# A new order of the first stage of a fused two-layer attention kernel: stacks in other PSUM banks, values turned in one go, binarized blocks between the first maxima

## The chip, the cores and the metric

The kernel runs as one launch on the 8 cores of one Trainium2 chip. Cores 0 to 3 are one die, 4 to 7 the other. All cores run the same program on their own half of a sequence; none talks to another. The time of an execution is the device time of the slowest core, in microseconds (us).

## What is computed

x has shape 4 x 1024 x 256. With xn = layernorm(x), layer 0 adds two branches to x:

```
q, k, v = xn @ wq.T + bq, xn @ wk.T + bk, xn @ wv.T + bv   # 16 heads, 4 kv heads, head size 16
q, k = rope(q), rope(k)                                    # t * cos + rotated(t) * sin
attention = softmax(causal(q @ k.T) / 4) @ v @ wo.T + bo
bw = sign(weight) * mean(|weight|) per row                 # "binarized"
x1 = x + attention + (xn @ bw.T + bias)
```

Layer 1 adds a gated mean with a SwiGLU projection, and a gelu-gated MLP with 4-bit weights. The change doesn't touch it.

## The kernel before

Each core takes one of the four sequences and one half of its rows as its own (512, chunk 1, `OWN`); chunk 0 is always the first 512 rows. The program has three blocks: `phase_a1` (the first stage: layernorm, projections, rope, the binarized branch, the first maxima), `phase_a2` (attention) and `phase_b` (layer 1). Inside a block each engine has a hand-written list of work; semaphores order them, and every engine takes its list strictly in order. A block begins when all engines are through the one before.

The first stage, for c in chunks 0 and 1:

- DVE `statistics`, POOL `norm_scales` (L206, L208), DVE `normalise` (L480) give xn, in one buffer for both chunks.
- PE `turn(c)` (L319) transposes xn into PSUM banks 0 and 1; ACT `x_hi` (L251) and DVE `x_lo` (L486) copy it out as a rounded part and a remainder.
- PE `project(c, js)` (L347): six output tiles j, one in each of the banks 2 to 7, each 6 matmuls of 512 columns (three products of parts, two halves of the contraction). Tile 0 holds k and v: v is copied by ACT `values` (L255).
- DVE `rotate(c, r)` for r = 0 (keys), 1, 2 (queries): three instructions (L499, L502, L507) that read banks 2+2r and 3+2r and write `qf`. ACT `hi_part` (L268) rounds `qf` to `qh`; POOL `lo_part` (L213) gives the remainder `ql`.
- PE `stack(c, r)` (L374): 8 matmuls on 32 rows each that spread parts over 64-row heads, into four banks given by `STACK_BANKS`; ACT `copy_stack` (L281 keys, L278 queries) copies them to `ks` or `qs` in two instructions of two banks each.
- PE `turn_values(c)` (L403), ACT `values_by_key` (L261) give `vv`.
- ACT `magnitudes`, DVE `binarize` (L445 to L456) give the binarized weights; PE `turn_weights` (L328), ACT `binarized_hi` (L242), DVE `binarized_lo` (L461).
- PE `binarized(c, ts)`: for each pair of row tiles a bias matmul on 2 rows (L389) and 12 matmuls of 256 columns (L55 to L57), then DVE `add_binarized` (L511) adds the pair to x in `x1`.
- `first_maxima`: 8 units, of widths 128, 128, 256, 256, 384, 384, 512, 512; PE `unit_products` (L581, and L585 for the mask) into one of two pairs of banks, DVE `unit_maximum` (L596). They read chunk 0 alone. Unit i waits for the maximum of unit i-2.

The PE list before is:

```
turn(0); project(0, 0..5); stack(0,0); turn(1); stack(0,1); stack(0,2)
project(1, 0..3); turn_values(0); turn_weights(); project(1, 4..5)
binarized(0, 0..3); stack(1,0); stack(1,1); turn_values(1)
units 0..3; stack(1,2); units 4, 5; binarized(1, 0..1); units 6, 7; binarized(1, 2..3)
```

Because stack(0,0) is put in banks 0 to 3, turn(1), which needs banks 0 and 1, waits for its copy. stack(1,2) and the two halves of binarized(1) stand behind most of the maxima.

Of the kernel before, what the change touches and what calls it, by code (L numbers as in the profile page):

```python
# [26 lines left out]
P = 128  # L27
# [52 lines left out]
ONES_COLUMN = 6  # L80
STACK_BANKS = [[(0, 2), (4, 2), (6, 4)], [(0, 2), (4, 2), (4, 2)]]

# [22 lines left out]
def phase_a1(nc, x, w0, w_bin, bias_cols, bias_rows, rope, picks, prefix_in, kept):  # L105
    with ExitStack() as ctx:
# [46 lines left out]
        LN_SIGNALS = 2  # L153
        BANK_BIN = (0, 2)
        BANK_V = (6, 0)
        MAX_BANKS = (0, 6)

# [66 lines left out]
        def _(act):  # L224
# [32 lines left out]

            def values_by_key(c):
                act.wait_ge(vt_ready, c + 1)
                act.wait_ge(fixed, 7)  # L260
                nc.scalar.activation(vv[:, :, TC * c:TC * c + TC, 0:D].rearrange("p g t d -> p t g d"),  # L261
                                     ps[:, BANK_V[c], 0:TC * KV * D].rearrange("p (t g d) -> p t g d", g=KV, d=D),
                                     ACT.Copy).then_inc(vo_done, 1)
# [27 lines left out]
            magnitudes()  # L291
            copy_stack(0, 0)
            hi_part(0, 1)
            x_hi(1)
            copy_stack(0, 1)
            hi_part(0, 2)
            copy_stack(0, 2)
            values_by_key(0)
            binarized_hi()
            values(1)  # L300
            hi_part(1, 0)
            copy_stack(1, 0)
            hi_part(1, 1)
            copy_stack(1, 1)
            values_by_key(1)
            hi_part(1, 2)
            copy_stack(1, 2)

        @block.tensor
        def _(pe):  # L310
            def turn(c):
                if c:

                    pe.wait_ge(stack_copied, stacks_copied(0, 0))
                for k in range(KE):
                    for t in range(TC):
                        if k == 0:
                            pe.wait_ge(xn_done, c * TC + t + 1)
                        mm_ = nc.tensor.transpose(ps[:, k, t * P:t * P + P], xn[:, t, k * P:k * P + P], ident[:, :])  # L319
                    mm_.then_inc(xt_ready, 1)  # L320

            def turn_weights():

                pe.wait_ge(w_bw, 3 + 2 * KE)
                pe.wait_ge(xl_done, 2 * KE)
                for k in range(KE):
                    for o in range(KE):
                        mm_ = nc.tensor.transpose(ps[:, k, o * P:o * P + P], wt[:, o, k * P:k * P + P], ident[:, :])  # L328
                    mm_.then_inc(w_bt, 1)

            def project(c, js):
                for j in js:
                    w, cols = TILES[j]
                    if c and j == 0:
                        pe.wait_ge(stack_copied, stacks_copied(0, 1))
                    if c and j == 2:
                        pe.wait_ge(stack_copied, stacks_copied(0, 2))
                    if c and j == 4:
                        pe.wait_ge(vo_done, 1)

                    for i, (weights, rows) in enumerate(((wh, xh), (wl, xh), (wh, xl))):
                        if j == 0 and i:
                            pe.wait_ge(*((w_lo, 1), (xl_done, (c + 1) * KE))[i - 1])
                        for k in range(KE):
                            if (i, j) == (0, 0):
                                pe.wait_ge(xh_done, c * KE + k + 1)
                            mm_ = nc.tensor.matmul(ps[0:cols, BANK_P + j, :], weights[:, k, w:w + cols], rows[:, c, k, :],  # L347
                                                   start=(i, k) == (0, 0), stop=(i, k) == (2, KE - 1))
                    mm_.then_inc(proj_ready, 1)

            def stack(c, r):

                pe.wait_ge(ql_done, c * NR + r + 1)
                if (c, r) == (0, 0):
                    pe.wait_ge(pick_done, 1)
                    pe.wait_ge(xl_done, KE)
                    pe.wait_ge(v_done, 1)
                elif (c, r) == (0, 1):
                    pe.wait_ge(stack_copied, stacks_copied(0, 0))
                elif (c, r) == (0, 2):  # L360
                    pe.wait_ge(stack_copied, stacks_copied(0, 1) - 1)
                elif (c, r) == (1, 0):
                    pe.wait_ge(bin_added, 2)
                    pe.wait_ge(v_done, 2)
                elif (c, r) == (1, 1):
                    pe.wait_ge(stack_copied, stacks_copied(1, 0))
                else:
                    pe.wait_ge(stack_copied, stacks_copied(1, 1))
                for piece, part in enumerate((qh, ql)):
# [9 lines left out]
            def binarized(c, ts):  # L379
                for t in ts:  # L380
                    bank = BANK_BIN[c] + t // 2
                    if t % 2 == 0:
                        if t == 0:
                            pe.wait_ge(rows_in, 32)
                            if c:
                                pe.wait_ge(stack_copied, stacks_copied(1, 2))
                            else:
# [10 lines left out]

            def turn_values(c):
                pe.wait_ge(v_done, c + 1)  # L400
                pe.wait_ge(stack_copied, stacks_copied(0, 2) - 1 if c == 0 else stacks_copied(1, 0) - 1)
                for t in range(TC):
                    mm_ = nc.tensor.transpose(ps[:, BANK_V[c], t * KV * D:(t + 1) * KV * D], vt[KV * D:P, c, t * P:t * P + P],  # L403
                                              ident[KV * D:P, KV * D:P])
# [3 lines left out]
            turn(0)  # L408
            project(0, range(6))
            stack(0, 0)  # L410
            turn(1)
            stack(0, 1)
            stack(0, 2)
            project(1, range(4))
            turn_values(0)
            turn_weights()
            project(1, range(4, 6))
            binarized(0, range(TC))
            stack(1, 0)
            stack(1, 1)  # L420
            turn_values(1)
            for i, u, scores in first_maxima():
                if i >= 2:
                    pe.wait_ge(max_done, i - 1)
                else:
                    pe.wait_ge(*((vo_done, 2), (rope_done, NC * 3 * NR))[i])
                unit_products(nc, kept, scores, 0, u).then_inc(max_ready, 1)
                if i == 3:
                    stack(1, 2)
                if i == 5:  # L430
                    binarized(1, range(0, 2))
                if i == 7:
                    binarized(1, range(2, 4))

        @block.vector
        def _(dve):
# [4 lines left out]
            def binarize():  # L441
# [11 lines left out]
                dve.wait_ge(w_bw, 2 * KE + 2)  # L453
                nc.vector.tensor_tensor(wt[:, :, :], wt[:, :, :], wb[:, :, :], ALU.add).then_inc(w_bw, 1)
                dve.wait_ge(w_hi, 2)
                nc.vector.tensor_tensor(wol[:, :, :], raw[:, :, W_O:W_ALL0], f32(woh[:, :, :]), ALU.subtract).then_inc(w_lo, 1)  # L456
# [69 lines left out]
            binarize()  # L526
            rotate(1, 0)
            binarized_lo()
            rotate(1, 1)
            for h in range(2):  # L530
                add_binarized(0, h)
            rotate(1, 2)
            for i, u, scores in first_maxima():
# [1144 lines left out]
```

## Time and profile before

| | us |
|---|---|
| median of 3 runs | 385.86 (384.1 to 389.5) |
| the profiled execution | 386.74 |
| its span on the slowest core, core 2 | 385.0 |
| spans of the eight cores | 371.9 to 385.0 |
| PE / DVE / ACT / POOL busy, core 2 | 335.9 / 248.4 / 189.0 / 142.5 |

The span runs from the first to the last instruction of a core; the profiled execution's own time is 1.7 us above it. Times below count from the start of the span. A busy PE is one with a matmul in flight, at whichever clock it is granted.

### The profile page before, as it was taken

How to read it: one execution, taken by the hardware profiler on the slowest of the kernel's cores; microseconds unless marked ns; L12 is line 12 of the kernel's file. 1: busy time of each engine (PE TensorE's matmuls, PEld its weight loads, DVE VectorE, ACT ScalarE, POOL GpSimd, SP SyncE). 2: the span in 40 equal slices, each digit the busy share in tenths (PEclk: the TensorE clock that was granted, in tenths of full speed). 3: DMA queues.
4: the chain of work that ended last, by engine and by line, in shares of the span. 5: the costliest groups of instructions: out<-in, count | busy, mean ns of one | idle time of the engine just before them, and what ended most of it. 6: DMA issues, size and time to landing. Idle time of an engine off the chain costs nothing. (4 is left out here: it accounts for less than half of the span.)

```text
span 385.0 us, 4895 instructions; the slowest of 8 cores (371.9 to 385.0 us)
## 1 busy us (share of the span) xinstructions
PE 335.9 (87%) x1846; PEld 212.1 (55%) x1846; DVE 248.4 (65%) x326; ACT 189.0 (49%) x342; POOL 142.5 (37%) x125
## 2 busy tenths in 40 slices
PE   0975948979999999999999885899699986999996
PEld 0643633634444434343444352688586865788885
DVE  3873424355774787879453698689976999951112
ACT  1544224004233686868795763456238953354331
POOL 3121111000111615045341277348916575575621
PEclk9986975555555599999999998699989999899999
DMA  7500000050000001020221020303321240001001
GB/s 205 184 0 2 1 0 0 2 138 0 1 2 1 2 1 57 0 57 1 58 62 50 1 56 0 94 19 89 75 57 55 56 109 0 0 2 54 2 1 54
DMA packets 9967, 14.87 MB, mean 39 GB/s; under 512 B 2356, under 2 KB 5176, under 8 KB 9944
## 3 DMA queue, kind: packets, MB, share of 16 engines
q1 hardware_dynamic: 9944, 14.57, 14.1%
q8 instruction: 14, 0.23, 0.2%
q14 instruction: 9, 0.07, 0.1%
HBM read 13.97 MB, written 0.52 MB: 38 GB/s over the span
## 5 line engine op out<-in xcount | busy, mean ns | idle before, releaser
L596 DVE TENSOR_REDUCE kept_mx<-t_ps 128x2 f32<-128x1024 f32 x64 | 62.7, 1019 | 20.8 <-PE t_ps L581 17.5
L984 ACT ACTIVATE t_pr<-t_ps 128x512 f32<-128x512 f32 (+3 forms) x128 | 48.9, 438 | 49.5 <-PE t_ps L1067 48.8
L1067 PE MATMUL t_ps<-kept_qs,kept_ks 64*128 64x512 f32 (+3 forms) x192 | 62.4, 448 | 5.5 <-ACT t_pr L984 2.5
L948 POOL TENSOR_SCALAR_AFFINE_SELECT t_pr<-t_pr 128x512 f32<-128x512 f32 x32 | 21.5, 672 | 110.4 <-ACT t_pr L984 110.4
L581 PE MATMUL t_ps<-kept_ks,kept_qs 64*128 64x512 f32 (+3 forms) x176 | 52.1, 495 | 1.2 <-DVE kept_mx L596 1.0
L1067 PEld LDWEIGHTS t_ps<-kept_qs,kept_ks 64*128 64x128 f32 x192 | 31.4, 212 | 33.8 <-ACT t_pr L984 17.3
L1045 PE MATMUL t_ps<-t_pr,kept_vv 128*32 128x512 f32 (+3 forms) x384 | 45.8, 553 | 1.3 <-POOL t_pr L948 1.3
L1265 POOL TENSOR_TENSOR b_fl<-b_gg,b_fh 128x512 fp32r<-128x512 f32 x23 | 34.2, 1489 | 31.8 <-ACT b_fh L1318 31.6
L981 ACT ACTIVATE t_pr<-t_ps,kept_prefix 128x512 f32<-128x512 f32 x64 | 39.3, 693 | 8.9 <-PE t_ps L1067 8.7
L581 PEld LDWEIGHTS t_ps<-kept_ks,kept_qs 64*128 64x128 f32 x176 | 26.1, 231 | 26.1 <-DVE kept_mx L596 16.1
L1497 DVE TENSOR_TENSOR b_gg<-b_ps,b_gg 128x512 f32<-128x512 f32 x24 | 16.3, 678 | 36.7 <-ACT b_gg L1311 36.7
L596 DVE TENSOR_REDUCE kept_mm<-t_ps 128x2 f32<-128x256 f32 (+3 forms) x24 | 19.6, 825 | 22.0 <-PE t_ps L585 21.7
L55 PE MATMUL b_ps<-early_more,kept_qs 128*128 128x512 f32 x56 | 25.2, 449 | 6.7 <-DVE b_gg L1497 3.9
L1318 ACT ACTIVATE b_fh<-b_gg 128x512 fp32r<-128x512 f32 x24 | 15.1, 629 | 19.8 <-DVE b_gg L1497 19.6
L1311 ACT ACTIVATE b_gg<-b_ps 128x512 f32<-128x512 f32 x24 | 14.2, 592 | 21.3 <-PE b_ps L57 21.3
L57 PE MATMUL b_ps<-early_more,kept_qs 128*128 128x512 f32 x56 | 24.0, 428 | 0.0
L56 PE MATMUL b_ps<-early_more,kept_qs 128*128 128x512 f32 x56 | 23.8, 425 | 0.0
L213 POOL TENSOR_TENSOR a_ql<-a_qf,a_qh 128x512 fp32r<-128x512 f32 (+1 forms) x6 | 8.0, 1336 | 37.0 <-ACT a_qh L268 37.0
L765 POOL TENSOR_TENSOR kept_qs<-early_stage,kept_qs 128x1024 fp32r<-128x1024 f32 x5 | 14.8, 2960 | 10.6 <-ACT kept_qs L759 10.6
L585 PE MATMUL t_ps<-kept_future,kept_identb 128*128 128x128 bf16 x112 | 18.4, 255 | 0.0
L55 PEld LDWEIGHTS b_ps<-early_more,kept_qs 128*128 128x128 f32 x56 | 11.6, 207 | 11.0 <-DVE b_gg L1497 4.5
L596 DVE TENSOR_REDUCE kept_mm<-a_ps 128x2 f32<-128x256 f32 (+3 forms) x8 | 6.5, 824 | 15.2 <-PE a_ps L585 15.0
(222 smaller groups left out, 727.1 us busy)
## 6 DMA issues: line engine op xcount, KB each, us to landing
early_stage<-in_w_swiglu SPq DMA_DIRECT2D x4, 512.0 KB, 4.1
early_stage<-in_gu_codes SPq DMA_DIRECT2D x8, 256.0 KB, 2.6
early_stage<-in_gu_scales SPq DMA_DIRECT2D x64, 32.0 KB, 2.0
a_xb<-in_x SPq DMA_DIRECT2D x2, 512.0 KB, 6.9
early_stage<-in_dn_codes SPq DMA_DIRECT2D x4, 256.0 KB, 2.6
early_stage<-in_dn_scales SPq DMA_DIRECT2D x32, 32.0 KB, 2.1
b_raw_out<-in_w_out SPq DMA_DIRECT2D x2, 512.0 KB, 3.9
a_raw<-in_w SPq DMA_DIRECT2D x1, 960.0 KB, 7.9
```

Source lines behind the costliest of these rows:

```text
L55: nc.tensor.matmul(out, lh, rh, start=start, stop=False, **more)
L56: nc.tensor.matmul(out, ll, rh, start=False, stop=False, **more)
L57: return nc.tensor.matmul(out, lh, rl, start=False, stop=stop, **more)
L581: mm_ = nc.tensor.matmul(scores[:, half, :], qs[rows, 2 * g + pair, qt * P:qt * P + P], ks[rows, g, k0:k0 + width], start=True, stop=not d ...
L585: mm_ = nc.tensor.matmul(scores[:, half, width - P:width], identb[:, :], future[:, :], start=False, stop=True)
L596: return nc.vector.tensor_reduce(dst, scores, AX_X, ALU.max)
L948: nc.gpsimd.affine_select(out=d, in_=d, compare_op=ALU.is_ge, fill=0.0, base=0, pattern=[[0, G], [1, P]], channel_multiplier=-1)\
L981: nc.scalar.activation(pr[:, k % P_SLOTS, i, off:CW], ps[:, score_bank(G * k + i), off:CW], ACT.Exp, bias=masked, scale=float(D) ** -0.5). ...
L984: nc.scalar.activation(pr[:, k % P_SLOTS, i, off:CW], ps[:, score_bank(G * k + i), off:CW], ACT.Exp, scale=float(D) ** -0.5).then_inc(exp_ ...
L1045: mm_ = nc.tensor.matmul(ps[32 * i:32 * i + 32, BANK_O, off:CW], vv[:, g, kt, :], pr[:, k % P_SLOTS, i, off:CW], start=(j == 0), stop=(j = ...
L1067: nc.tensor.matmul(ps[:, score_bank(u), off:CW], ks[rows, g, kt * P:kt * P + P], qs[rows, 2 * g + i // 2, c * CW + off:c * CW + CW], start ...
L1265: nc.gpsimd.tensor_tensor(fl[:, u % FRING, :], gg[:, u % FRING, :], f32(fh[:, u % FRING, :]), ALU.subtract)\
```

## The change

Four edits, all in `phase_a1`:

1. `STACK_BANKS`, `BANK_BIN`, `BANK_V` and `MAX_BANKS` give other banks, and the waits of PE follow them.
2. turn(1) stands ahead of stack(0,0), and the later PE, ACT and DVE lists are re-ordered; project(1) is cut in three pieces around stack(0,2) and the turns; each stack of chunk 1 is followed by half of binarized(0) or by the maxima.
3. `turn_values` and `values_by_key` work once for both chunks (8 transposes and one copy of 512 columns, for 2 x 4 and two copies of 256).
4. binarized(1) is done one row tile at a time, after each second unit of the first maxima. `output_lo` (L456) is a function of its own, one rotation later.

```diff
-STACK_BANKS = [[(0, 2), (4, 2), (6, 4)], [(0, 2), (4, 2), (4, 2)]]
+STACK_BANKS = [[(2, 4), (6, 0), (6, 0)], [(2, 4), (2, 4), (6, 2)]]
-        BANK_BIN = (0, 2)
-        BANK_V = (6, 0)
-        MAX_BANKS = (0, 6)
+        BANK_BIN = (0, 6)
+        BANK_V = 2
+        MAX_BANKS = (4, 0)
...
             hi_part(0, 0)
             magnitudes()
-            copy_stack(0, 0)
             hi_part(0, 1)
             x_hi(1)
+            copy_stack(0, 0)
+            hi_part(0, 2)
             copy_stack(0, 1)
-            hi_part(0, 2)
+            values(1)
             copy_stack(0, 2)
-            values_by_key(0)
+            hi_part(1, 0)
+            values_by_key()
             binarized_hi()
-            values(1)
-            hi_part(1, 0)
+            hi_part(1, 1)
             copy_stack(1, 0)
-            hi_part(1, 1)
+            hi_part(1, 2)
             copy_stack(1, 1)
-            values_by_key(1)
-            hi_part(1, 2)
             copy_stack(1, 2)
...
                 if c:
-                    pe.wait_ge(stack_copied, stacks_copied(0, 0))
+                    pe.wait_ge(xl_done, KE)
...
             def turn_weights():
...
-                pe.wait_ge(xl_done, 2 * KE)
+                pe.wait_ge(stack_copied, stacks_copied(0, 2))
...
                     if c and j == 0:
-                        pe.wait_ge(stack_copied, stacks_copied(0, 1))
+                        pe.wait_ge(stack_copied, stacks_copied(0, 0) - 1)
                     if c and j == 2:
-                        pe.wait_ge(stack_copied, stacks_copied(0, 2))
+                        pe.wait_ge(stack_copied, stacks_copied(0, 0))
                     if c and j == 4:
-                        pe.wait_ge(vo_done, 1)
+                        pe.wait_ge(stack_copied, stacks_copied(0, 2) - 1)
...
                 if (c, r) == (0, 0):
                     pe.wait_ge(pick_done, 1)
-                    pe.wait_ge(xl_done, KE)
                     pe.wait_ge(v_done, 1)
+                    pe.wait_ge(rope_done, 3 * 2)
                 elif (c, r) == (0, 1):
-                    pe.wait_ge(stack_copied, stacks_copied(0, 0))
+                    pe.wait_ge(rope_done, 3 * NR)
+                    pe.wait_ge(xl_done, 2 * KE)
                 elif (c, r) == (0, 2):
-                    pe.wait_ge(stack_copied, stacks_copied(0, 1) - 1)
+                    pe.wait_ge(stack_copied, stacks_copied(0, 1))
                 elif (c, r) == (1, 0):
-                    pe.wait_ge(bin_added, 2)
-                    pe.wait_ge(v_done, 2)
+                    pe.wait_ge(vo_done, 1)
+                    pe.wait_ge(rope_done, 3 * NR + 3 * 2)
...
             turn(0)
             project(0, range(6))
+            turn(1)
             stack(0, 0)
-            turn(1)
             stack(0, 1)
+            project(1, range(2))
             stack(0, 2)
-            project(1, range(4))
-            turn_values(0)
+            project(1, range(2, 4))
+            turn_values()
             turn_weights()
             project(1, range(4, 6))
-            binarized(0, range(TC))
             stack(1, 0)
+            binarized(0, range(0, 2))
             stack(1, 1)
-            turn_values(1)
+            binarized(0, range(2, 4))
+            stack(1, 2)
             for i, u, scores in first_maxima():
                 if i >= 2:
                     pe.wait_ge(max_done, i - 1)
                 else:
-                    pe.wait_ge(*((vo_done, 2), (rope_done, NC * 3 * NR))[i])
+                    pe.wait_ge(*((stack_copied, stacks_copied(1, 1)), (bin_added, 2))[i])
                 unit_products(nc, kept, scores, 0, u).then_inc(max_ready, 1)
-                if i == 3:
-                    stack(1, 2)
-                if i == 5:
-                    binarized(1, range(0, 2))
-                if i == 7:
-                    binarized(1, range(2, 4))
+                if i % 2:
+                    binarized(1, range(i // 2, i // 2 + 1))
...
             rotate(1, 0)
+            output_lo()
+            rotate(1, 1)
             binarized_lo()
-            rotate(1, 1)
+            rotate(1, 2)
             for h in range(2):
                 add_binarized(0, h)
-            rotate(1, 2)
```

## Rows read from the trace of the kernel before

**Rows 1.** Spans and mean granted clock of cores
```profile
core 1: 373.4 us, clock 0.913
core 2: 385.0 us, clock 0.857
```

**Rows 2.** Waits in 8 to 80 us, core 2: total, times, longest
```profile
PE a_ps L374 <- POOL a_ql L213: 8.5, 3, 4.2
...
PE a_ps L319 <- ACT kept_ks L281: 2.2, 1, 2.2
...
PE a_ps L581 <- ACT kept_vv L261: 1.7, 1, 1.7
```

**Rows 3.** PE timeline of core 2: start, us, operation, count, idle before
```profile
22.21 0.73 PE L374 MATMUL a_ps<-a_qh,a_pick 32*128 32x512 f32 x4
...
25.61 1.57 PE L319 MATMUL a_ps<-kept_ident,a_xn 128*128 128x128 f32 x8 [2.20 <-ACT kept_ks L281]
...
34.06 1.22 PE L347 MATMUL a_ps<-a_xh,a_wh 128*128 128x512 f32 x2
...
36.58 0.63 PE L347 MATMUL a_ps<-a_xh,a_wh 128*64 128x512 f32 x2
...
37.97 0.63 PE L347 MATMUL a_ps<-a_xh,a_wh 128*128 128x512 f32 x2
...
44.78 1.12 PE L389 MATMUL a_ps<-a_brow,a_ones 2*128 2x512 f32 x2
...
47.44 1.12 PE L389 MATMUL a_ps<-a_brow,a_ones 2*128 2x512 f32 x2
...
59.77 0.48 PE L581 MATMUL a_ps<-kept_ks,kept_qs 64*128 64x128 f32 x2 [1.68 <-ACT kept_vv L261]
...
62.92 0.80 PE L374 MATMUL a_ps<-a_qh,a_pick 32*128 32x512 f32 x4
...
66.26 2.04 PE L389 MATMUL a_ps<-a_brow,a_ones 2*128 2x512 f32 x2 [0.23 <-ACT kept_qs L278]
...
71.08 0.79 PE L581 MATMUL a_ps<-kept_ks,kept_qs 64*128 64x512 f32 x2
...
79.17 1.01 PE L1030 MATMUL t_ps<-kept_ident,kept_mm 128*4 128x128 f32 x4 [1.05 <-PEq L106]
```

**Rows 4.** The page's clock row, core 2, 40 slices of 9.6 us
```profile
PEclk9986975555555599999999998699989999899999
```

**Rows 5.** DVE and POOL timelines, core 2
```profile
24.06 0.69 DVE L507 TENSOR_TENSOR a_qf<-a_ps,a_t 128x512 f32<-128x512 f32 x1
...
72.24 2.36 DVE L596 TENSOR_REDUCE kept_mm<-a_ps 128x2 f32<-128x1024 f32 x2 [5.22 <-PE a_ps L585]
...
78.15 0.69 DVE L511 TENSOR_TENSOR kept_x<-a_ps,a_xb 128x512 f32<-128x512 f32 x1 [2.95 <-PE a_ps L57]
...
26.15 1.26 POOL L213 TENSOR_TENSOR a_ql<-a_qf,a_qh 128x512 fp32r<-128x512 f32 x1 [5.85 <-ACT a_qh L268]
31.26 1.58 POOL L213 TENSOR_TENSOR a_ql<-a_qf,a_qh 128x512 fp32r<-128x512 f32 x1 [3.85 <-ACT a_qh L268]
```

**Rows 6.** PE of core 1: timeline, then a window (third from the end: granted clock)
```profile
73.58 0.51 PE L581 MATMUL a_ps<-kept_ks,kept_qs 64*128 64x512 f32 x2
...
78.01 0.60 PE L1030 MATMUL t_ps<-kept_ident,kept_mm 128*4 128x128 f32 x4 [1.05 <-PEq L106]
78.54 0.33 PE L581 MATMUL t_ps<-kept_ks,kept_qs 64*128 64x128 f32 x2
...
79.49 0.38 PE L581 MATMUL t_ps<-kept_ks,kept_qs 64*128 64x256 f32 x2
...
100.00:134.00 34.00, 31.28 (x214) 13.87 (x216) 30.69 (x35) 21.91 (x47) 10.96 (x12) 0.94 0.00 1
```

**Rows 7.** PE timeline of core 3, whose input comes later
```profile
24.22 0.73 PE L374 MATMUL a_ps<-a_qh,a_pick 32*128 32x512 f32 x4
...
79.22 0.60 PE L1030 MATMUL t_ps<-kept_ident,kept_mm 128*4 128x128 f32 x4 [1.05 <-PEq L106]
```

More of the change, by code:

```diff
@@ L256, in values, with values_by_key @@
                                      bias=bcol[KV * D:P, 4:5]).then_inc(v_done, 1)
-            def values_by_key(c):
-                act.wait_ge(vt_ready, c + 1)
+            def values_by_key():
+                act.wait_ge(vt_ready, 1)
                 act.wait_ge(fixed, 7)
-                nc.scalar.activation(vv[:, :, TC * c:TC * c + TC, 0:D].rearrange("p g t d -> p t g d"),
-                                     ps[:, BANK_V[c], 0:TC * KV * D].rearrange("p (t g d) -> p t g d", g=KV, d=D),
+                nc.scalar.activation(vv[:, :, :, 0:D].rearrange("p g t d -> p t g d"),
+                                     ps[:, BANK_V, :].rearrange("p (t g d) -> p t g d", g=KV, d=D),
                                      ACT.Copy).then_inc(vo_done, 1)
@@ L367, in stack @@
                 else:
-                    pe.wait_ge(stack_copied, stacks_copied(1, 1))
+                    pe.wait_ge(rope_done, 3 * NR + 3 * NR)
+                    pe.wait_ge(stack_copied, stacks_copied(1, 1) - 1)
                 for piece, part in enumerate((qh, ql)):
@@ L385, in binarized @@
                             if c:
-                                pe.wait_ge(stack_copied, stacks_copied(1, 2))
+                                pe.wait_ge(stack_copied, stacks_copied(1, 2) - 1)
                             else:
@@ L397, in binarized, with turn_values @@
                         mm_.then_inc(bin_ready, 1)
[L399 to L403, printed above, removed]
+            def turn_values():
+                pe.wait_ge(v_done, NC)
+                pe.wait_ge(rope_done, 3 * NR + 3)
+                for t in range(TT):
+                    at = t % TC * P
+                    mm_ = nc.tensor.transpose(ps[:, BANK_V, t * KV * D:(t + 1) * KV * D], vt[KV * D:P, t // TC, at:at + P],
                                               ident[KV * D:P, KV * D:P])
@@ L454, in binarize, with output_lo @@
                 nc.vector.tensor_tensor(wt[:, :, :], wt[:, :, :], wb[:, :, :], ALU.add).then_inc(w_bw, 1)
+            def output_lo():
                 dve.wait_ge(w_hi, 2)
```

## The prediction

> **What bounds the kernel now.** I read the spans of the cores first. One execution has cores from 372 to 385 us, and its time is that of the worst: core 2 at 385.0, core 1 at 373.4 [rows 1]. Next the view of waits, cut to the first stage, because the change touches nothing else: in it PE waited 8.5 us for `ql` from POOL, 2.2 us for the copy of the key stack ahead of turn(1), and 1.7 us for `vv` ahead of the first maxima [rows 2]. No other engine is full there; the stage is a chain through PE, and its end is what matters: the second block's first matmul comes at 79.17 on core 2, right behind DVE's last add, 78.15 + 0.69 [rows 3, 5]. Last the clock. Core 2's row has 5 tenths, the level of 1.2 GHz, from about 58 to 134 us, after PE had stood still again and again in the slices before; a slice with 6 stands around 29 to 38 [rows 4]. So the holes cost twice: their own length, and the slower matmuls after them.
>
> Costs of the same work at the two levels, start to start: a projection tile 2.5 (34.06 to 36.58) against 1.4 (36.58 to 37.97); a pair of binarized row tiles 4.8 (66.26 to 71.08) against 2.66 (44.78 to 47.44) [rows 3]. The first four units of the maxima took 3.15 at 1.2 GHz (59.77 to 62.92) [rows 3]; at 2.4 GHz two of width 128 took 0.95 and one of 512 took 0.65 (73.58 plus its length and mask; I take 0.65 from 0.95 / 2 = 0.48 at 128 and 0.17 for the width) [rows 6], so with 0.53 and 0.59 between them all eight take 4.5, and 4.5 x 3.15 / 2.0 = 7.1 at 1.2 GHz. A stack of 8 matmuls takes 1.2 at either level (22.21 until PE goes idle at 25.61 - 2.20 = 23.41) [rows 3].
>
> **The change, walked through on core 2's times.** I lay the new PE list out from the end of project(0), 22.2, at 2.4 GHz, and ask at each step who is late.
>
> Turn(1) needs only `x_lo(0)`, long done, so the 2.2 us wait goes: 1.6 us, to 23.9. stack(0,0), 1.2, to 25.1; it now needs rotation (0,1) out of banks 4 and 5, which DVE has done ahead of its rotation (0,2) that ends at 24.06 + 0.69 = 24.75 [rows 5]. stack(0,1) goes to banks 6, 7, 0, 1 and so waits for rotation (0,2) and for both `x_lo(1)`, which DVE makes next, 2 x 0.69, until 26.1: a new wait of 1.0 us, with the whole PE list queued behind it. To 27.3. project(1) tiles 0 and 1, 2.8, to 30.1: the first half of the key copy (2 x 1.05 on ACT from 25.1; one copy is the 2.20 of the old wait) is out by 26.2. stack(0,2) to 31.3: the ACT list gives `hi_part(0,2)` at 27.2 to 27.8, POOL 1.6 until 29.5 [rows 5], and the copy of stack(0,1), 1.9, ends at 29.7; both are in time by half a microsecond. This is where 4.2 of the 8.5 us of waiting for `ql` go: the projection stands in the hole. Tiles 2 and 3 to 34.1, the 8 value transposes and 4 weight transposes about 1.5, to 35.6, tiles 4 and 5 to 38.4. stack(1,0) to 39.6: its `ql` is ready at about 35.3. Half of binarized(0), 2.7, to 42.3, while ACT copies stack(1,0), until 41.8; stack(1,1) to 43.5; the other half to 46.1, while `hi_part` and `lo_part` of (1,2) pass (41.8 to 43.8) and stack(1,1) is copied (until 45.5); stack(1,2) to 47.3. The other 4.05 us hole, the 1.7 us for `vv`, and the 0.8 us ahead of stack(1,0) are filled so. Then units and single row tiles in turn: 4.5 + 2 x 2.66 = 9.8, to 57.1.
>
> DVE now ends last: the last two maxima are 1.2 us each (72.24, 2.36 for two) [rows 5]; the seventh unit leaves PE at about 55.7, so the maxima end at 58.1, and both adds of chunk 1, left to the end of DVE's list, 0.6 and 0.69, end at 59.4. With the old 0.33 from the last add to the first matmul (78.84 to 79.17) the second block starts at 59.7 instead of 79.17: 19.5 us earlier. The single values copy instead of two, and the later `output_lo`, are worth nothing either way: both run on engines that wait there, the copy 4 us ahead of its use; uncovered they would cost 0.4 and 0.7 us.
>
> **What the clock takes back.** From 22.2 to 27.3 the new list has only transposes, two stacks and 1.0 us idle, and in the same place the old one fell to 1.2 GHz (slice 6) with a 2.2 us hole [rows 4]. I expect it to fall still. Before, the level rose within 2 to 5 us of dense projection on the various cores; half of some 4.2 us is 2.1 us lost. Bounds: nothing, if it holds; 5.2, four tiles at 1.2 us more with the rest of a fifth. I take 2.1. In the tail the maxima of 64 rows alternate with short row tiles; all of it at 1.2 GHz would add (7.1 - 4.5) + 2 x 2.15 = 6.9, less 1.0 that DVE would no longer trail: 5.9. The old tail was slow on core 2, and fast at its end on core 1, which still had its unit at 73.58 [rows 6]. I take 1.6, between 0 and 5.9 and nearer to nothing because PE comes into it without a hole.
>
> Core 3 ends project(0) 2.0 us later than core 2 (24.22 against 22.21), but starts the second block at the same time (79.22 against 79.17) [rows 7, 3]: the holes absorbed the late input. With them gone it stays late. Half of the cores are such, so 1.0 us for the worst core (0 to 2.0).
>
> Everything after the stage is unchanged, and so, I assume, is its worst core's length, 385.0 - 79.2 = 305.8. Sum against the profiled execution's own 386.74: -19.5 + 2.1 + 1.6 + 1.0 = -14.8, so 371.9. It lies 0.9 above the median of 385.86; against the median the forecast is 371.0.
>
> One rule speaks against a step. POOL's `lo_part` took 1.26 beside little DVE work and 1.58 when a DVE subtraction of two SBUF operands lay beside its start [rows 5]. The Trainium skill, SBUF — State Buffer, section "SBUF: two separate sides", says that VectorE instructions with two SBUF inputs and GpSimd ones lock a shared port pair for a whole instruction; the 1.58 agrees. By it `lo_part(0,2)` at 27.9 would first wait for `binarize`'s subtraction and addition, until 28.8, and stack(0,2) would start at 30.2 for 30.1. That is 0.1 us, and the sum above uses 1.6.
>
> **The rivals.**
>
> A, the clock holds through the first stage. For it: the longest hole is 1.0 instead of 4.2. Against: the old list fell in 24 to 34 on short holes too [rows 4]. Then -19.5 + 1.0: 367.4 by the median's scale.
>
> B, the clock falls and stays low over much of the stage: the single row tiles with bias matmuls and the stacks never let it rise. All slow from 22.2: turn 2.2, six stacks 7.4, six tiles 15.4, transposes 2.2, four pairs 19.2, units 7.1, hole 1.0, sum 54.5, to 76.7, plus 1.4 of DVE and 0.3: 78.4, a gain of 0.8. A half-way case, 69, gives 376 to 379. For it: the slow stretch of 60 to 80 on core 2. Against: the old list ran the projections and binarized(0) of 37 to 50 at the high level.
>
> C, the second block profits as well. Its length is 305.8 on core 2, but 373.4 - 78.0 = 295.4 on core 1, where the granted clock in 100 to 134 is 0.94 and not one half [rows 6, 4]: 10.4 us for some 34 us, 0.31 us for each. If the new ending makes all eight cores rise early, the time is 371.0 - 10.4 = 360.6. Against: core 1 came in at the high level, lost it, and what follows is unchanged; one unlucky core of eight is enough.
>
> D, slower: the same clock, the other way. The stage is slow to the end as in B (gain 0.8), and the second block, entered at another point, stays at 1.2 GHz for longer than core 2 did. It decides from 0.8 / 0.31 = 2.6 us of more slow time, and costs more than 2% from (7.7 + 0.8) / 0.31 = 27 us; with 36 us it would be 386 - 0.8 + 11.2 = 396. For it: core 2 shows that 76 us of full PE can pass at the low level. Against: it needs both.
>
> E, the new order doesn't overlap as written: a chain ACT, POOL, PE is late at stack(0,2) or stack(1,2). The slack there is 0.6 and 2.3 us; if each were late by 3 us, 377.
>
> **How the numbers follow.** Forecast 0.50, between 365 and 377 of its own; A 0.17; B 0.12, half of it within 2%; C 0.10; D 0.03; E 0.08, of it a quarter within 2%. A measurement of this kernel tells about 2% from no change, that is 378.1 to 393.6. Faster: 0.50 + 0.17 + 0.06 + 0.10 + 0.06 = 0.89; within 2%: 0.06 + 0.02 + 0.01 of D = 0.09; slower 0.02. The range takes in A, the nearer part of C and the better half of B: 362 to 379.
>
> **What would show it.** Right: no idle over 0.5 us on PE between 27 and 57 us; turn(1) directly behind project(0); a wait of about 1 us ahead of stack(0,1), ended by DVE's `x_lo`; the second block's first matmul at 59 to 66 us on all cores, later by some 2 us on those with late input; its length after that between 295 and 306. Wrong: the start of the second block past 70 us, or a POOL wait above 2 us ahead of a stack, or a worst core whose second block is longer than 308.

## The result, and the profile after

The changed kernel takes 374.6 us in the median of 4 runs (372.2 to 376.6), the kernel before 386.4 of its own 4: a ratio of 0.9637, 95% interval 0.9518 to 0.9757. On the forecast's scale, 0.9637 x 385.86, that is 371.9; 371.0 was forecast. The profiled execution took 372.17.

The spans of its cores, for [rows 1]:

```profile
core 1: 356.0 us, clock 0.942
core 2: 370.4 us, clock 0.866
```

PE's timeline on core 2, for [rows 3] (start, us, operation, count, idle before):

```profile
21.66 1.04 PE L317 MATMUL a_ps<-kept_ident,a_xn 128*128 128x128 f32 x8
22.63 0.74 PE L374 MATMUL a_ps<-a_qh,a_pick 32*128 32x512 f32 x4
...
25.65 0.80 PE L374 MATMUL a_ps<-a_qh,a_pick 32*128 32x512 f32 x4 [1.81 <-DVE a_xl L487]
...
26.80 1.22 PE L345 MATMUL a_ps<-a_xh,a_wh 128*128 128x512 f32 x2
...
32.16 0.51 PE L374 MATMUL a_ps<-a_qh,a_pick 32*128 32x512 f32 x4
...
32.84 0.74 PE L345 MATMUL a_ps<-a_xh,a_wh 128*128 128x512 f32 x2
...
43.45 0.51 PE L374 MATMUL a_ps<-a_qh,a_pick 32*128 32x512 f32 x4
...
44.01 1.02 PE L389 MATMUL a_ps<-a_brow,a_ones 2*128 2x512 f32 x2
...
60.03 1.01 PE L1032 MATMUL t_ps<-kept_ident,kept_mm 128*4 128x128 f32 x4 [2.50 <-PEq L106]
```

Turn(1) stands directly behind project(0); the one hole is the 1.81 ahead of stack(0,1), ended by `x_lo` as foreseen. The two tiles at 26.80 take 5.4 us: the clock has fallen (granted 0.50 from 25.2 to 32.0). The second block starts at 60.03 for 79.17.

DVE, core 2, for [rows 5]; the third row is one to keep for later:

```profile
56.16 2.35 DVE L598 TENSOR_REDUCE kept_mm<-a_ps 128x2 f32<-128x1024 f32 x2 [1.38 <-PE a_ps L587]
58.43 1.28 DVE L512 TENSOR_TENSOR kept_x<-a_ps,a_xb 128x512 f32<-128x512 f32 x2
...
26.67 1.74 DVE L451 TENSOR_TENSOR a_wt<-a_wt,a_wb 128x512 f32<-128x512 f32 x1
28.44 0.69 DVE L453 TENSOR_TENSOR a_wt<-a_wt,a_wb 128x512 f32<-128x512 f32 x1
```

and POOL beside it:

```profile
26.57 1.28 POOL L213 TENSOR_TENSOR a_ql<-a_qf,a_qh 128x512 fp32r<-128x512 f32 x1 [2.49 <-ACT a_qh L268]
```

The page's clock row, for [rows 4]; a slice is 9.3 us here:

```profile
PEclk9987997555556999999997585899899998999999
```

On core 2 the first stage now has the full clock in nearly all slices; then come the same long slices at 5 tenths, up to 118 us. Cores 0, 3, 5, 6 and 7 had fallen to 1.2 GHz before that, at 50 to 53 us, in the tail of the stage. Windows of core 2, then of core 1 (PE busy first, granted clock third from the end):

```profile
82.00:118.00 36.00, 35.94 (x169) 15.78 (x172) 25.16 (x30) 16.55 (x36) 8.99 (x10) 0.51 0.00 1
```
```profile
82.00:118.00 36.00, 33.32 (x228) 14.70 (x225) 30.74 (x35) 22.40 (x47) 10.95 (x12) 0.93 0.00 1
```

Same program, same 36 us: core 1 gets through 228 matmuls and core 2, always busy, through 169. That is most of the difference between the two spans: from the second block's first matmul on, core 2 took 310.4 us and core 1 295.7.

So I cut each core's span at two points: the end of project(0), and the first matmul of the second block. "Stage" is the time between them, "second part" what follows to the end. "Slow" is the time in the second part at 1.2 GHz, summed over windows of 2 us by what the granted clock lacks of full (so that a stretch at 0.81, as e10 and e12 have, counts in part). In the mean over the eight cores:

| profiled execution | stage | second part (least to most) | slow in it |
|---|---|---|---|
| before | 55.7 | 298.8 (295.0 to 305.8) | 46.7 |
| before, again (e10) | 56.1 | 304.1 (294.9 to 310.1) | 68.2 |
| changed | 39.6 | 302.0 (295.7 to 310.4) | 60.2 |
| changed, again (e5) | 38.7 | 299.4 (295.6 to 303.1) | 49.9 |

The stage is 16.8 us shorter (55.9 less 39.1, the means of two). The second part differs between two profiles of one kernel as much as between the kernels. A steadier measure is the mean of the eight spans of an execution, over the undisturbed executions of all groups: 377.2 us for the kernel before (19 executions, 374.6 to 380.8), 363.5 for the changed one (4, 361.3 to 367.0). That is 13.7 us less, and not 16.8: some 3 us seem to be given back in the second part, though four executions that lie 6 us apart don't settle it. Some executions had a lower clock on a whole die, among them the profiled ones of e2, e3, e6 and e8; they are left out of the ratios, and where an experiment below has no ratio too few were free of it, so that its profile is read instead.

### The profile page after: what moved, and what is told of

Same layout as the page of the kernel before. It is cut to its first block and busy times, and to the rows that moved or that the text cites. A ratio compares the mean times of both kernels' runs of the same rounds, so it can differ in the third digit from the quotient of the medians.

```text
span 370.4 us, 4892 instructions; the slowest of 8 cores (356.0 to 370.4 us)
## 1 busy us (share of the span) xinstructions
PE 334.6 (90%) x1846; PEld 212.1 (57%) x1846; DVE 246.4 (67%) x326; ACT 189.1 (51%) x341; POOL 141.6 (38%) x125
## 5 line engine op out<-in xcount | busy, mean ns | idle before, releaser
L598 DVE TENSOR_REDUCE kept_mx<-t_ps 128x2 f32<-128x1024 f32 x64 | 62.7, 1018 | 21.7 <-PE t_ps L583 18.4
L1069 PE MATMUL t_ps<-kept_qs,kept_ks 64*128 64x512 f32 (+3 forms) x192 | 64.5, 469 | 2.8 <-ACT t_pr L986 1.6
L1069 PEld LDWEIGHTS t_ps<-kept_qs,kept_ks 64*128 64x128 f32 x192 | 32.8, 224 | 33.1 <-ACT t_pr L986 15.5
L1047 PE MATMUL t_ps<-t_pr,kept_vv 128*32 128x512 f32 (+3 forms) x384 | 48.4, 582 | 0.7 <-POOL t_pr L950 0.7
L55 PE MATMUL b_ps<-early_more,kept_qs 128*128 128x512 f32 x56 | 25.2, 450 | 6.7 <-DVE b_gg L1499 3.8
L55 PEld LDWEIGHTS b_ps<-early_more,kept_qs 128*128 128x128 f32 x56 | 11.6, 207 | 10.9 <-DVE b_gg L1499 4.4
L587 PEld LDWEIGHTS t_ps<-kept_future,kept_identb 128*128 128x128 bf16 x112 | 6.8, 103 | 15.3 <-issue 13.4
```

The costliest lines, as they stand in the source:

```text
L55: nc.tensor.matmul(out, lh, rh, start=start, stop=False, **more)
L587: mm_ = nc.tensor.matmul(scores[:, half, width - P:width], identb[:, :], future[:, :], start=False, stop=True)
L598: return nc.vector.tensor_reduce(dst, scores, AX_X, ALU.max)
L1047: mm_ = nc.tensor.matmul(ps[32 * i:32 * i + 32, BANK_O, off:CW], vv[:, g, kt, :], pr[:, k % P_SLOTS, i, off:CW], start=(j == 0), stop=(j = ...
L1069: nc.tensor.matmul(ps[:, score_bank(u), off:CW], ks[rows, g, kt * P:kt * P + P], qs[rows, 2 * g + i // 2, c * CW + off:c * CW + CW], start ...
```

## The experiments

Theory 1: the stage is a chain through PE, and what it gains passes through one for one. Theory 2: the whole time hangs on where TensorE's clock rises in the second block. e8, e9 and e12 start from e7, all others from the changed kernel; e10 is the kernel before.

**e1, the hole ahead of turn(1) put back.**

```diff
+            copy_stack(0, 0)
             hi_part(0, 1)
             x_hi(1)
-            copy_stack(0, 0)
...
                 if c:
                     pe.wait_ge(xl_done, KE)
+                    pe.wait_ge(stack_copied, stacks_copied(0, 0))
...
+            stack(0, 0)
             turn(1)
-            stack(0, 0)
```

> The changed kernel with turn(1) behind stack(0,0) and its copy again (banks and everything later as changed). Theory 1 (the stage is a chain through PE; each hole costs its length and some slow matmuls after it, the second block then takes what it takes): a hole of about 2.2 us is back ahead of turn(1), both x_lo(1) come 2.4 us later, and the second block starts 2.4 to 4 us later than in the changed kernel on each core (62.5 to 64 on a core that had 60.0), whole time 375 to 378. Theory 2 (the whole time is set by where TensorE's clock rises again in the second block, and the first stage only shifts that): the start moves by the same 2.4 to 4, but the whole time moves by anything between -5 and +8, as the length of the second part changes by more than 3 us on most cores.

Stage 42.0, second part 301.6 (292.7 to 310.5), 376.9 us, ratio 0.9737 (0.9595 to 0.9879). PE's waits from 22 to 67 us, core 0:

```profile
PE a_ps L318 <- issue: 2.2, 1, 2.2
PE a_ps L375 <- DVE a_xl L488: 1.5, 1, 1.5
```

The second is that of the changed kernel; the first, ahead of turn(1) (L318 here), is the hole put back. Idle in all is 4.0 for 2.1. The stage is 2.9 longer than the 39.1 of the first two profiles of the changed kernel: the hole's length and a little over. Theory 1 as to the stage; single cores move by more, as theory 2 said. In the whole time the intervals of this ratio and the changed kernel's overlap.

**e2, all of binarized(1) behind the maxima.**

```diff
-                if i % 2:
-                    binarized(1, range(i // 2, i // 2 + 1))
+            for t in range(TC):
+                binarized(1, range(t, t + 1))
```

> The changed kernel with all of binarized(1) behind the eight first maxima instead of between them. Theory 1: the maxima come back to back, DVE's 6.7 us of them is done near 55 us, then 5.3 us of binarized matmuls stand alone on PE: the second block starts 0 to 2 us later than in the changed kernel. Theory 2: no difference in the start to speak of, but cores that lose the clock in the tail (five of eight in the changed kernel, near 50 us) get other clocks, and come into the second block at 2.4 GHz; its length falls to 295 to 300 on more than three cores, whole time 367 to 372. If the interleaving is worth nothing at all, the time is that of the changed kernel, about 0.964 of before.

Stage 38.7, second part 302.6 (295.9 to 311.8). Neither expectation: the end isn't later, and the second part isn't shorter. PE now waits 0.7 us for DVE's maxima, and on all eight cores the clock fell at 48 to 51, within the maxima, so that the matmuls behind them began slow. Its times were 368.8 to 391.3, and it has no ratio. By itself the interleaving is worth nothing that this run shows.

**e3, eight extra matmuls ahead of stack(0,0).**

> The changed kernel with 8 extra matmuls of 512 columns (results thrown away) between turn(1) and stack(0,0), where PE stands still 1.8 us later. Theory 1: the clock falls at 26 to 28 us because of the thin stretch; with the extra work it holds, the two tiles after stack(0,1) take 2.8 us instead of 5.4, less about 1 us for the key copy that comes later: the second block starts 1.5 to 2.5 us earlier, whole time 372 or lower. Theory 2: the stage may end earlier, but the whole time doesn't follow; the second part is as long as before or longer. If the fall has nothing to do with the thin stretch: start 0 to 1.7 us later.

No core fell before 47 us, stage 40.3, second part 302.0, 373.0 us, ratio 0.956 (0.9421 to 0.9699), not to be told from the changed kernel's. Inconclusive on its question: in e2, whose list is the changed one up to the maxima, no core fell early either, and in e11 seven of eight did not, without any filler. The filler cost about 1 us: three cores of e4 without an early fall, and the same stage, took 38.8 to 39.5.

**e4, sixteen extra matmuls at the opening of the second block.**

```diff
+            pe.wait_ge(unit_done, 4)
+            for i in range(16):
+                nc.tensor.matmul(ps[:, 7, :], ks[:, 0, 0:P], ks[:, 0, 0:CW], start=True, stop=True)
             for n, (g, c) in enumerate(ITEMS):
                 pe.wait_ge(shift_in[n % 2], (n // 2 + 1) * 32)
```

> The changed kernel with 16 extra matmuls of 512 columns on 128 rows (results thrown away) at the opening of the second block, behind its first six units and ahead of the wait for the shift rows. They take 3.5 us at 2.4 GHz and 6.8 at 1.2, of which up to 2 lie in an old wait. Theory 1: they only cost: the second part gets 2 to 6 us longer, whole time 376 to 381. Theory 2: the clock rises within them or soon after instead of 24 to 58 us into the block; at 0.31 us for each us of slow clock that gives 6 to 15 back on the worst cores: second part 296 to 301 on nearly all cores, whole time 362 to 368.

The clock rose at 68 to 73 us on all eight cores instead of 84 to 118; on five it fell again at 75 to 80, for some 10 us. Slow time in the second part 38.9 (60.2 in the changed kernel's profile), its length 299.7 (293.9 to 302.7), with the 16 matmuls in it. The whole ranged from 367 to 382, with no ratio. Theory 2 right in kind, too large in size.

**e5, the changed kernel once more.**

> The changed kernel once more, beside the others of this group. Both theories: from the end of project(0) to the second block 37.5 to 40.8 us on each core, and the mean over the eight cores' spans 364 to 366, for 377.5 to 379 before. Theory 1 (the first stage's gain passes through one for one): second part of the same mean length as before, 298.8 within 1. Theory 2 (some of it is given back in the second block, because TensorE's clock is low for longer there): mean length 301 to 303.

Stage 38.7, second part 299.4: within theory 1's range, short of theory 2's 301 to 303. The mean of the spans was 361.4 for the 364 to 366 that both expected. On core 7, which had no slow clock in it at all, the stage took 35.5.

**e6, the old tail.** binarized(0) whole ahead of stack(1,0), stack(1,1) right behind, stack(1,2) after unit 3, and halves of binarized(1) after units 5 and 7, as before.

> The changed kernel with the old order of the tail: binarized(0) whole ahead of stack(1,0), stack(1,1) right behind it, stack(1,2) after unit 3, and the halves of binarized(1) after units 5 and 7. Only the early re-ordering and the one turn of the values are left. Theory 1 (each hole is worth its length and the slow matmuls behind it): the hole ahead of stack(1,1) is back (about 2.1 us for the key copy of two banks), one of about 2 ahead of the first unit, and 0.5 or so behind; stage from the end of project(0) 4 to 9 us longer than the changed kernel's 39.6, mean over the cores' spans 368 to 373. Theory 2: the stage gets longer too, but by how much the whole time moves is not fixed by it. If only the early part mattered: 0 to 1 us.

Stage 46.3, second part 300.1, 381.0 us, ratio 0.9923 (0.9839 to 1.0006). PE's waits, 22 to 70 us, core 2:

```profile
PE a_ps L374 <- ACT kept_ks L281: 2.3, 1, 2.3
PE a_ps L585 <- ACT kept_qs L278: 2.0, 1, 2.0
PE a_ps L374 <- DVE a_xl L489: 1.8, 1, 1.8
```

The first two are the holes named; idle 6.3 for 2.1. 4.2 us of holes make 7.1 us of stage: with them comes more time at 1.2 GHz in the stage, 20.5 us for 10.8. This ratio's interval lies clear of the changed kernel's. Of the 16.8 us gained, the tail's order is 7.1 and the place of turn(1) 2.9; the other 6.8 no run takes apart.

**e7, the bias matmuls split.**

`brow_h` is the bias row rounded, `brow_l` its remainder.

```diff
-                        nc.tensor.matmul(ps[:, bank, :], ones[:, :], brow[:, :, :].rearrange("p t e -> p (t e)"),
-                                         start=True, stop=True)
+                        for j, part in enumerate((brow_h, brow_l)):
+                            nc.tensor.matmul(ps[:, bank, :], ones_r[:, :], part[:, :, :].rearrange("p t e -> p (t e)"),
+                                             start=j == 0, stop=j == 1)
```

> The changed kernel with each bias matmul of the binarized branch (512 columns in float32, 1.02 us at 2.4 GHz, four of them in the stage) made as two matmuls on rounded parts, 0.2 to 0.25 each; two small ACT and one DVE instruction make the parts while those engines wait. The result is the same sum. Theory 1: PE is the chain of the stage almost throughout, so 4 x 0.55 = 2.2 us come off its length, less up to 0.4 where stack(1,1) then waits for the key copy: 37.5 to 38, mean of the cores' spans down by 1.5 to 2.5. Rival (DVE's list of maxima and adds, or the copies, are the bound of the tail): less than 1 us.

Core 5, where L398 stands for the L389 of 1.02 us:

```profile
41.18 0.39 PE L398 MATMUL a_ps<-a_brow_h,a_ones_r 2*128 2x512 f32 x1
41.41 0.38 PE L398 MATMUL a_ps<-a_brow_l,a_ones_r 2*128 2x512 f32 x1
41.73 0.38 PE L55 MATMUL a_ps<-a_wh,a_xh 128*128 128x256 f32 x1
```

0.55 from the first to L55, for 0.95 (44.01 to 44.96) in the changed kernel. Stage 35.4 (34.1 to 37.0), 3.7 less, and below the 37.5 to 38 expected: 1.6 is from the matmuls, and the rest goes with the clock, which held to 56 us or longer on all cores (3.4 us slow in the stage for 10.8). Yet 372.9 us, ratio 0.9766 (0.9595 to 0.9938): in its profile three cores had 91 us of slow clock in the second part and 310 to 312 us of length. The mean of its spans was 361.4; the time is that of the worst core, and by it this kernel can't be told from the changed one.

**e8, e7 with binarized(1) last.**

> The same bias matmuls as in the run before, and all of binarized(1) behind the eight maxima. Theory 1: the two savings add: 1.0 (measured once for this order: 38.66 against 39.6) and 2.2; stage 36.5 or a little under, mean of the cores' spans 361 to 363. Rival: behind the maxima PE runs alone and DVE has only adds left, so the bias matmuls count in full there, while the units before them are paced by DVE's maxima (6.7 us) and not by PE: then the two save less together than alone.

Stage 38.7, second part 298.9 (294.4 to 305.8), 374.9 us, ratio 0.9815 (0.9712 to 0.9917). The savings didn't add, they cancelled: the clock fell at 50 to 55 on all cores, and core 6 shows what a split bias costs there, 1.15 us to the next matmul at 59.50 for 0.55:

```profile
58.35 0.79 PE L398 MATMUL a_ps<-a_brow_h,a_ones_r 2*128 2x512 f32 x1
58.95 0.62 PE L398 MATMUL a_ps<-a_brow_l,a_ones_r 2*128 2x512 f32 x1
```

So the interleaving does matter in e7, by 3.3 us. The rival had the two saving less together than alone; that nothing would be left I had not expected. Its reason, DVE's pace, is the smaller part: idle is 0.7 us more, slow clock in the stage 12.8 us for 3.4.

**e9, e7 with 8 extra matmuls at the opening and one ahead of each of the first 24 score matmuls.**

```diff
+                        if u < 24:
+                            nc.tensor.matmul(ps[:, score_bank(u), 0:CW], ks[:, 0, 0:P], ks[:, 0, 0:CW], start=True, stop=True)
                         nc.tensor.matmul(ps[:, score_bank(u), off:CW], ks[rows, g, kt * P:kt * P + P],
```

> The kernel with split bias matmuls (e7) with extra dense matmuls of 512 columns in the opening of the second block: 8 behind its first six units and one ahead of each of the first 24 score matmuls (results thrown away). They take 32 x 0.22 = 7 us at 2.4 GHz, part of it while PE waits for the shift rows or for DVE. Theory 2 (the length of the second part is a fixed length plus about 0.28 us for each us of slow clock, and the slow stretch is what differs between cores): the clock rises within 10 us of the block's start on all cores and mostly stays; slow clock after the start falls from 35 to 92 us on the various cores to 10 to 35, second part 292 to 300 on every core, whole time 358 to 365. Rival (the dense matmuls cost more than the clock returns, or the clock falls again as soon as they end): second part 298 to 308 as now, whole time 368 to 376.

Slow time 26 to 36 on every core, second part 302.5 (300.3 to 305.9), 367.6 us, ratio 0.9581 (0.9361 to 0.9801). The spread between cores is gone, but the extra work costs about what the clock returns: 302.5 is the rival's number.

**e10, the kernel before again.**

> The kernel before, for a second profile. Stage from the end of project(0) to the second block 55 to 57 us with 13 idle, as in the first profile. Theory 1: second part 298 to 300 in the mean over the cores, and with the changed kernel's 299.4 to 302 the same within its spread. Theory 2: at or below 299, shorter than the changed kernel's, with less slow clock.

Stage 56.1, as in the first profile. Second part 304.1, 68.2 slow: outside both expectations. But this execution took 391.7 us, and on cores 6 and 7 the granted clock stood at 0.81 for 99 and 74 us of it besides; core 7:

```profile
126.80:184.80 58.00, 54.96 (x353) 24.01 (x351) 45.24 (x52) 40.31 (x80) 21.23 (x19) 0.81 0.06 19
```

The mean of its spans, 383.4, lies above all 19 of the kernel before (374.6 to 380.8); those of the first profile, 377.4, lie in their middle. So it shows how far one profile can stray, and can't be the measure of the second part before. Two things suggest that the change gives some 2 to 3 us back there: the spans are 13.7 us shorter and the stage 16.8, and the mean second part of the changed kernel and of e1, e2, e3, e5, e6, e7, e8 and e11 is 300.9, for 298.8 in the first profile of the kernel before. It isn't settled, and why it should be so is not shown.

**e11, the values in two copies.**

> The changed kernel with the values copied out for each chunk apart (two ACT copies of 256 columns, 0.39 each, for one of 0.60; the transposes stand where they stood). Prediction's step: worth nothing, as ACT waits there and the copy is needed 3 us later: stage 37 to 41 as the changed kernel's, mean of the spans 362 to 366. If ACT were in the chain there: 0.2 us longer, too small to see in the spans, but seen as a wait of PE ahead of stack(1,0).

Stage 38.2 (35.5 to 40.7), second part 298.5; no wait ahead of stack(1,0). Worth nothing, as predicted.

**e12, as e9 with 12 instead of 24.**

> As e9, with one extra matmul ahead of each of the first 12 score matmuls instead of 24 (and the 8 in the opening): 20 in all instead of 32. Over the 88 cores of the eleven profiles without extra work in the second block its length is 285.7 + 0.275 x (us of slow clock in it), with a scatter of 0.9; e9 had 31 us slow and 302.5, so its 32 extra matmuls cost 8.3 us, 0.26 each. If the clock stays up once it has risen: 31 us slow, 285.7 + 8.5 + 5.2 = 299.4 on every core, stage as in e7 and e9 (35.4 to 35.8), spans 356 to 361, whole time 361 to 365, and 3 us better than e9. If it needs the dense matmuls to stay up: it falls again near 76 us on some cores as with the 16 of e4, those get 10 to 40 us more slow clock and 302 to 311, whole time 366 to 373.

Second part 297.3 (295.8 to 299.7), slow 31, stage 34.5; 361.7 us in the median of 6 (358.1 to 364.1), ratio 0.9354 (0.9279 to 0.9430), some 3% under the changed kernel and the best of all. Its worst and best core, and its clock row:

```profile
core 0: 359.9 us, clock 0.929
...
core 2: 351.3 us, clock 0.954
```
```profile
PEclk9998997699998999999996586989999898999999
```

The long run of 5s is gone. The spans lie within 9 us, those of the changed kernel within 14.

## Why the prediction was right, and where it missed

**What bounds the stage.** Right. Putting a hole back costs its length and more (e1, e6), taking work off PE gains more than the work (e7), splitting ACT's copy costs nothing (e11). The two costs of a hole can be added up. Over the 24 cores of the changed kernel's profiles and e11's the stage is a straight line, 35.9 + 0.29 x (us at 1.2 GHz in it), with a scatter of 0.4 us. With that price, in means over the eight cores:

| from, to | idle | at 1.2 GHz | work on PE | sum | measured |
|---|---|---|---|---|---|
| before, changed | -11.0 | -20.7 | 0 | -17.0 | -16.8 |
| changed, e1 | +1.8 | +3.9 | 0 | +3.0 | +2.9 |
| changed, e6 | +4.1 | +9.7 | 0 | +6.9 | +7.1 |
| changed, e7 | 0 | -7.4 | -1.6 | -3.7 | -3.7 |
| changed, e8 | +0.7 | +2.0 | -1.6 | -0.3 | -0.4 |

So of the 16.8 us some 11 are PE standing still and some 6 slow matmuls.

**The walk at 2.4 GHz.** 37.5 us from project(0) to the second block; cores without a slow stretch took 35.5 (e5 and e11). Two terms were too large, and for one reason: costs measured at 1.2 GHz stood in a walk at 2.4. turn(1) took 1.0 (21.66 to 22.63), not 1.6. And "a stack takes 1.2 at either level" put two kinds of stack into one. In the changed kernel's profile a key stack takes 1.03 to 1.21 at 2.4 GHz (22.63 until PE goes idle at 25.65 - 1.81 = 23.84); a query stack takes 0.57 to 0.67 at 2.4 GHz (43.45 to 44.01, 32.16 to 32.84) and 1.16 at 1.2 (25.65 to 26.80). The row that the prediction read, at 22.21, is a key stack at 2.4; its 1.2 at the lower level is that of query stacks. That makes four query stacks some 2.2 us too long. Against that, the hole ahead of stack(0,1) was 1.8 for 1.0, as turn(1) was done sooner; its end, 25.65, was forecast as 26.1. DVE's end at 59.71 and the start at 60.03 lie close to the walk's 59.4 and 59.7, but by luck: core 2 had 2.6 us of slow tiles in it, which the walk leaves out.

**What the clock takes back.** 2.1 at the early fall and 1.6 in the tail, 3.7 in all; the changed kernel's mean stage, 39.1, is 3.6 above the 35.5. Core by core neither is a size but a draw. On core 2 the early fall cost 5.4 - 2.8 = 2.6 and the tail nothing; the six cores of e11 that fell in the tail, five of them with no early fall, took 38.6 to 40.7, over 3 us more than 35.5. That there may be no early fall (e2, e3) the prediction held possible in its rival A; that the clock holds through the whole stage, as A has it, happened on three of these 24 cores (core 7 of e5, cores 4 and 7 of e11).

**The late input.** The sign came true and the reason is wrong. Core 3 started the second block at 65.25 and core 7 at 65.50, with project(0) done at 24.6 and 25.0, for 60.03 and 21.7 on core 2. But the holes of the kernel before had not absorbed a late input either: in its first profile the stage is 55.0 to 57.0 us on all cores, and core 6, which ended project(0) at 24.41, started the second block at 81.35. Cores 2 and 3 started together because core 2 had 5.3 us more at 1.2 GHz in the stage and 0.5 more idle. So the term of 1.0 us had nothing to pay for.

**The port.** The rule that I weighed, of the Trainium skill, SBUF — State Buffer, "SBUF: two separate sides", held, with the parts exchanged. `lo_part(0,2)` came first, 26.57 to 27.85, at its usual 1.28, and it was DVE's subtraction of two SBUF operands that took 1.74, for the 0.69 that it took on all cores of the kernel before. It ended 0.56 us behind POOL's instruction. On core 3 of e5 the subtraction came first, and kept its 0.69, while POOL's instruction took 1.68; then DVE's addition, begun within POOL's, was the long one:

```profile
28.06 0.69 DVE L451 TENSOR_TENSOR a_wt<-a_wt,a_wb 128x512 f32<-128x512 f32 x1
28.79 1.65 DVE L453 TENSOR_TENSOR a_wt<-a_wt,a_wb 128x512 f32<-128x512 f32 x1
...
28.21 1.68 POOL L213 TENSOR_TENSOR a_ql<-a_qf,a_qh 128x512 fp32r<-128x512 f32 x1 [2.72 <-ACT a_qh L268]
```

DVE had slack: on core 2 it waited 0.64 us for PE next.

**The second block.** Here the prediction missed a step: it took 305.8, the length on one core in one execution, as the worst core's from then on. One of its own signs of being wrong, a worst core whose second block is longer than 308, came true: in the profile after it was 310.4, on core 2. Over the 88 cores of the eleven profiles without extra work in the second block the length is a straight line, 285.7 + 0.275 x slow (least squares, scatter 0.9 us, correlation 0.99); slow lies between 30 and 92 us whatever the first stage does, and the worst of eight is a draw between 302 and 312. Core 2 gained 19.1 at the start of the second block (79.17 to 60.03) and lost 4.6 behind it, 14.6 in the span. The sum forecast 14.8, with its terms for the clock and the input already taken off. That the two agree so closely is luck, since the start came 4.3 us sooner than the sum has it, and the second part was 4.6 longer; and the ratio's interval is some 4.6 us to either side. Rival C's price, 0.31 us for each us, was of the right size (0.275), and e4, e9 and e12 bear its mechanism out; that the new ending alone would bring it didn't happen. Rivals B, D and E are out: no core had the clock low throughout the stage, and PE never waited for POOL in it.

What stays open is why the clock mostly rises at one of three places, some 22, 42 or 57 us after the second block's start, which core gets which (two profiles of one kernel differ in it), and whether the earlier start of the second block costs some 3 us in it.

## What to carry to other kernels

Read each core's span in two parts, cut at a point that the change can't reach beyond; a worst core compared with a worst core mixes the edit with a draw. When you lay out a new order, take each step's cost from a row at the clock that the walk assumes. A hole in TensorE's list costs its length plus slow matmuls behind it, here 7.1 us for 4.2, so fill holes with independent dense work first. And where the engine is "100% busy" at the low clock, try dense matmuls among its work: 20 useless ones of them made the eight cores nearly alike, and with the split bias matmuls brought 3% more, which the split alone did not. By the straight line above they cost an estimated 0.26 us each in e9 and 0.15 in e12.

## What the hardware did that I had not expected

PE was busy for 35.94 of 36 us on core 2 at a granted clock of 0.51. The Trainium skill, TensorE: Matmul & The Clock Gate, "What's actually happening", has the clock follow how busy the engine has recently been; by the profile's busy time that doesn't hold here, and the measurement decides. A second thing: of two stacks of 8 matmuls on 32 rows each, at 2.4 GHz the query stack takes 0.57 to 0.67 us and the key stack 1.03 to 1.21. The code takes the query stack's rows from four places (0, 32, 64, 96) and the key stack's from two (0, 32); that this is the reason no run tests. And the 2-row float32 bias matmul took 0.95 us where two on rounded parts took 0.55.
